# A graph network on one core: projecting before summing in the three hops

### What does this kernel compute?

```python
h = relu(layernorm(x))
for i in range(3):
    h = h * out_norm[:, None]
    h = segment_sum(h[src], dst)
    h = h * in_norm[:, None]
    h = h @ W[i] + b[i]
    if i < 2: h = relu(h)
x = x + h
h = relu(layernorm(x))
for l in range(2):                       # edges and self loops
    g = (h @ W_att[l]).reshape(n, 4, 64)
    alpha = leaky_relu((g * att_src).sum(-1)[src] + (g * att_dst).sum(-1)[dst])
    w = softmax of alpha over the edges of each dst
    h = segment_sum(w * g[src], dst) + b_att[l]
    if l == 0: h = relu(h)
out = x + h
```

### What does the change do?

Summing over edges and projecting commute, so each table now holds rows already projected by the hop's weights. W[0] is applied in the preparation, to rows that are centred and rectified but not yet scaled; the row scales are applied to the table's blocks afterwards. W[1] and W[2] are applied between the hops, as a projection was before. After hop 3 there is no convolution projection: the sums become the result by a scale and the addition of x, and the attention projection follows tile by tile, with the layer scales applied at its eviction in groups of tiles. The biases of hops 2 and 3 are put into the accumulators as their starting value, times the square root of the in-degree; the sign of the residual row is reversed. Accumulators before attention are cleared by VectorE instead of GpSimd, evictions of projections move to ScalarE, part of x is read back during hop 3, and the column sums of the attention weights are taken inside earlier loops.

```diff
+XE = 4
+STAGE = (NT - XE * TB) * C
+GROUPS = [(0, 2), (2, 7)] + [(a, a + 7) for a in range(7, 49, 7)]
...
+                if k == HOPS - 1:
+                    sp.wait_ge(table_stored, 16 * NI * HOPS)
+                    for q in range(XE):
+                        x_rows(q, x_early, 0)
...
+            sp.wait_ge(products_done, CR + HOPS * S)
+            for q in range(XE, NI):
+                x_rows(q, x_late, XE * TB)
+            sp.dma_start(x_late[0:NREST, NFULL - XE * TB, :], x[NFULL * P:N, :]).then_inc(row_block_in[NI], 16)
...
+            for t in range(NT):
+                pool.wait_ge(ln_stats, t + 1)
+                pool.nop(nofuse=True)
+                nc.gpsimd.tensor_scalar(xa[:, t, :], xa[:, t, :], stat3[:, t, 0:1], 0.0, ALU.add, ALU.max
+                                        ).then_inc(x_ready, 1)
...
+            def clear(k):
+
+                pool.wait_ge(norm_sq, 2)
+                pool.wait_ge(binit_in, 16 * (k + 1))
+                for t in range(0, NT):
+                    if k:
+                        pool.wait_ge(nb_ready, NT + t + 1)
+                    else:
+                        pool.wait_ge(summed, t + 1)
                     pool.nop(nofuse=True)
-                    nc.gpsimd.tensor_copy(acc[:, bass.ds(i * AW, AW)], zrow[:, :]).then_inc(acc_clear, 1)
+                    nc.gpsimd.tensor_scalar(acc[:, t * AW:t * AW + C], binit[:, :], sdeg[:, t:t + 1], None, ALU.mult
+                                            ).then_inc(acc_clear, 1)
 
...
-            pool.wait_ge(stored, 16 * NI)
-            clear(HOPS)
...
-            act.wait_ge(x_in, 16 * 8)
-            for t in range(NT):
-                link(nc.scalar.activation(scrap, xa[:, t, :], ACT.Copy, scale=1.0 / C, accum_out=stat3[:, t, 0:1]))
-                link(nc.scalar.activation(scrap, xa[:, t, :], ACT.Square, scale=-1.0,
-                                          bias=stat3[:, t, 0:1], accum_out=stat3[:, t, 1:2]))
-            nc.scalar.copy(t1[:, 2:3], stat3[:, 0, 0:1]).then_inc(ln_stats, 1)
+            act.wait_ge(consts, 2)
+            link(nc.scalar.copy(t1[:, 1:2], ones[:, 0:1]))
+
+            base = chain[0]
+
+            def copy_rows_T(m, t):
+
+                act.wait_ge(rows_T, m * NT + t + 1)
+                past(act, projected, m * NT + t - 1)
+                nc.scalar.copy(aT[:, (t % 2) * C:(t % 2 + 1) * C], pso[t % 2][:, 0:C]).then_inc(rows_T_copied, 1)
+
+            for s in range(NT + 4):
+                t = s
+                if t < NT:
+                    if t % TB == 0:
+                        act.wait_ge(row_block_in[t // TB], 16)
+                    if t == NFULL:
+                        act.wait_ge(row_block_in[NI], 16)
+                        act.wait_ge(pads_set, 6)
+                    nc.scalar.activation(scrap[:, (t % 2) * C:(t % 2 + 1) * C], xa[:, t, :], ACT.Copy, scale=-1.0 / C,
+                                         accum_out=stat3[:, t, 0:1]).then_inc(act_chain, 1)
+                t = s - 1
+                if 0 <= t < NT:
+                    act.wait_ge(act_chain, base + t + 1)
+                    nc.scalar.activation(scrap[:, (2 + t % 2) * C:(3 + t % 2) * C], xa[:, t, :], ACT.Square,
+                                         bias=stat3[:, t, 0:1], accum_out=stat3[:, t, 1:2]).then_inc(ln_stats, 1)
+                t = s - 3
+                if 0 <= t < NT:
+                    copy_rows_T(0, t)
+                t = s - 4
+                if 0 <= t < NT:
+                    act.wait_ge(projected, t + 1)
+                    nc.scalar.copy(xa[:, t, :], main[2 + t % 2][:, 0:C]).then_inc(staged, 1)
+            chain[0] += NT
 
             def root(dst_, n):
                 act.wait_ge(norm_in, n)
                 nc.scalar.activation(dst_, dst_, ACT.Sqrt).then_inc(norm_sq, 1)
 
-            root(rstd[:, :], 1)
-            root(onorm[:, :], 2)
-            act.wait_ge(norm_ready, 1)
-            for t in range(NT):
-                nc.scalar.activation(xa[:, t, :], xa[:, t, :], ACT.Relu, scale=rstd[:, t:t + 1],
-                                     bias=nbias[:, t:t + 1]).then_inc(ln_rows, 1)
+            root(norms[:, :], 1)
...
+            def evacuate(m, t, width, scale):
+
+                i, j = t // TB, t % TB
+                if j == 0:
+                    act.wait_ge(table_stored, 16 * (NI * m + max(i - 1, 0)))
+                    if m >= HOPS:
+                        past(act, tv_read, (m - HOPS) * NI + i - 1)
+                act.wait_ge(projected, m * NT + t + 1)
+                nc.scalar.activation(staged_rows(m, i, j, width), main[t % 2][:, 0:width], ACT.Copy, scale=scale
+                                     ).then_inc(staged, 1)
+
...
+            def rectify_centred(t):
+
+                act.wait_ge(stat_ready, t + 1)
+                nb_free(3, t)
+                nc.scalar.activation(nb_of(t), sums_of(t), ACT.Relu, scale=-1.0, bias=stat3[:, t, 0:1]
                                      ).then_inc(nb_ready, 1)
 
-            for k in range(HOPS - 1):
-                if k == 0:
-                    root(inorm[:, :], 3)
-
-                def tiles(i, last):
-
-                    act.wait_ge(table_stored, i * 16 + (16 * (NI * (k + 1)) - 16))
-                    for j in range(TB):
-                        if not (last and j + 2 >= TB):
-                            feed_sums(k, i * TB + j + 2, (j + 2) % TB)
-                        act.wait_ge(proj_read, 2 + k * NT + i * TB + j + 1)
-                        nc.scalar.activation(staged_rows(i, j, C), tmp[:, (j % 2) * C:(j % 2 + 1) * C], ACT.Relu,
-                                             scale=onorm[:, bass.ds(i * TB + j, 1)]).then_inc(staged, 1)
-
-                act.wait_ge(added, 4 + (k + 1) * S)
-                for j in range(2):
-                    feed_sums(k, j, j)
-                for i in range(0, NI - 1):
-                    tiles(i, False)
-                tiles(NI - 1, True)
-            act.wait_ge(added, 4 + HOPS * S)
-            for i in range(0, NI):
-                for j in range(TB):
-                    feed_sums(HOPS - 1, i * TB + j, j)
-
-            root(rstd[:, :], 4)
-            act.wait_ge(norm_ready, 2)
-            def feed(m, ready, scaled):
-
-                for i in range(0, NI):
-                    for j in range(TB):
-                        t = i * TB + j
-                        act.wait_ge(ready[0], ready[1] + t + 1)
-
-                        act.wait_ge(rows_T, CR + m * NT + t + (0 if j == 0 else -1))
-                        to, a = nb[:, (j % 2) * C:(j % 2 + 1) * C], acc[:, bass.ds(t * AW, C)]
-                        if scaled:
-                            nc.scalar.activation(to, a, ACT.Relu, scale=rstd[:, bass.ds(t, 1)],
-                                                 bias=nbias[:, bass.ds(t, 1)]).then_inc(nb_ready, 1)
-                        else:
-                            nc.scalar.activation(to, a, ACT.Relu).then_inc(nb_ready, 1)
-
-            feed(HOPS, (mid_ready, 0), True)
+            rectify_centred(0)
+            rectify_centred(1)
+            copy_rows_T(3, 0)
+            for t in range(NT):
+                if t + 2 < NT:
+                    rectify_centred(t + 2)
+                if t + 1 < NT:
+                    copy_rows_T(3, t + 1)
+                for g in range(len(GROUPS)):
+                    if GROUPS[g][0] == t:
+                        root(rstd[:, GROUPS[g][0]:GROUPS[g][1]], 3 + g)
+                        act.wait_ge(norm_ready, g + 1)
+                evacuate(3, t, PW, rstd[:, t:t + 1])
+
...
+            pe.wait_ge(wc_in, 16)
+            for i in range(NH):
+                hist(i, i + 1)
+                if i == 1:
+                    pe.wait_ge(chunks_ready, 1)
+                    nc.tensor.matmul(main[0][:, 0:KB * NT], ones[:, :], cmpf, start=True, stop=True)
+                    nc.tensor.matmul(main[1][:, 0:KB * NT], ones[:, :], cmpl, start=True, stop=True
+                                     ).then_inc(counts_sum, 1)
+                for t in (2 * i - HIST_LEAD, 2 * i + 1 - HIST_LEAD):
+                    if t >= 0:
+                        turn(0, t)
+                    if t >= 1:
+                        multiply(0, t - 1, wc, C)
             nc.tensor.matmul(psad[:, 0:NT], zero_b, zero_b[:, 0:NT], start=False, stop=True,
                              skip_group_check=True).then_inc(hist_done, 1)
+            for t in range(2 * NH - HIST_LEAD, NT):
+                turn(0, t)
+                multiply(0, t - 1, wc, C)
+            multiply(0, NT - 1, wc, C)
 
...
+            pe.wait_ge(staged, NT)
             for k in range(HOPS):
                 conv(k)
                 pe.wait_ge(added, 4 + (k + 1) * S)
-                pe.wait_ge(w_in, 32 * (k + 1))
-                project(k, wc, C)
+                if k < HOPS - 1:
+                    pe.wait_ge(wc_in, 16 * (k + 2))
+                    project(k + 1, wc, C)
...
```

(204 more changed lines are left out.)

383 lines of the change are left out of this document (178 added, 205 removed).

### Where does the old version spend its time?

One profiled execution on the slowest core, in us unless ns is written; L12 is line 12 of the kernel. 1 busy time (PEld: TensorE's weight loads), 2 busy tenths in 40 slices (PEclk: granted clock), 3 DMA queues, 4 the chain that ended last, 5 costly groups with the idle time before them and its releaser, 6 DMA issues.

```text
span 5872.2 us, 108831 instructions
## 1 busy us (share of the span) xinstructions
PE 4049.2 (69%) x15164; PEld 2684.9 (46%) x15164; DVE 3860.2 (66%) x12735; ACT 2134.0 (36%) x6977; POOL 4060.7 (69%) x4342
## 2 busy tenths in 40 slices
PE   6666666766666667666666668877787577777773
PEld 5434444544444444444444455554454344545442
DVE  7655555555555555555555757777777767777777
ACT  5000000100000002000000158888888288888883
POOL 2777777567777765777777047777775577777775
PEclk9877777777777778777777878888888878888886
DMA  3343333333333333333333234444443344444444
GB/s 114 108 112 106 106 106 106 94 105 106 106 106 106 106 94 106 106 106 106 106 106 106 93 102 110 110 109 110 110 110 88 99 110 110 109 110 110 110 109 143
DMA packets 311842, 627.31 MB, mean 107 GB/s; under 512 B 87063, under 2 KB 182511, under 8 KB 311182
## 3 DMA queue, kind: packets, MB, share of 16 engines
q0 software_dynamic: 192928, 530.18, 31.9%
q1 hardware_dynamic: 111902, 88.77, 4.8%
q10 hardware_dynamic: 6384, 1.39, 0.2%
HBM read 573.49 MB, written 47.33 MB: 106 GB/s over the span
## 4 chain that ended last, share of the span: by engine, by line
PE 34%; DVE 19%; DMA 18%; issue 12%; POOL 11%; DVEq 3%; ACT 3%; SPq 0%; POOLq 0%; ACTq 0%
PE main L878 21%; DMA ring<-conv_tab,csrc 14%; DVE acc L1200 7%; POOL ring L597 6%; PE main L1006 6%; POOL ring L607 3%; DMA ring<-attn_tab,sidx 3%; PE main L898 3%; DVEq L1200 2%; DVE ring L1501 2%; PE pso L925 1%; POOL ring L632 1%; DVE ad L1395 1%; DVE tmp L1250 1%; PE pso L890 1%
## 5 line engine op out<-in xcount | busy, mean ns | idle before, releaser
L597 POOL DMA_INDIRECT ring<-conv_tab,csrc x2346 | 2224.3, 948 | 751.4 <-issue 452.8
L1200 DVE TENSOR_TENSOR acc<-acc,main 128x257 f32 (+1 forms) x4160 | 1769.9, 425 | 1366.4 <-PE main L878 963.0
L878 PE MATMUL main<-ring,oh 128*128 x4992 | 1926.7, 547 | 1063.5 <-SPq L430 737.4
L878 PEld LDWEIGHTS main<-ring,oh 128*128 128x128 f32 x4992 | 1264.1, 274 | 1723.3 <-issue 1499.6
L607 POOL DMA_INDIRECT ring<-attn_tab,sidx x1664 | 1601.1, 962 | 526.8 <-issue 370.4
L1006 PE MATMUL main<-ring,oh 128*128 128x264 f32 x3328 | 1239.2, 484 | 111.7 <-ACT ring L773 102.0
L773 ACT ACTIVATE ring<-ring 128x64 f32<-128x64 f32 x3328 | 913.0, 341 | 0.0
L1192 DVE TENSOR_SCALAR oh<-iota,dloc 128x128 f32<-128x128 f32 x2505 | 771.3, 308 | 166.3 <-issue 96.9
L687 ACT ACTIVATE nb<-acc 128x256 f32<-128x256 f32 x147 | 58.0, 404 | 2082.6 <-DVE acc L1200 1982.0
L1006 PEld LDWEIGHTS main<-ring,oh 128*128 128x128 f32 x3328 | 606.6, 224 | 267.7 <-DVE ring L1501 188.2
L751 ACT ACTIVATE oh<-iota,dloc 128x128 f32<-128x128 f32 x1752 | 555.5, 392 | 18.6 <-DMA attn_tab<-oh 18.6
(11 more groups left out here) (214 smaller groups left out, 2740.8 us busy)
## 6 DMA issues: line engine op xcount, KB each, us to landing
ring<-conv_tab,csrc POOLq DMA_INDIRECT x2346, 2.7
ring<-attn_tab,sidx POOLq DMA_INDIRECT x1664
attn_tab<-oh SPq DMA_DIRECT2D x14, 910.0 KB, 4.2
conv_tab<-oh SPq DMA_DIRECT2D x14, 896.0 KB, 4.0
ring<-attn_tab SPq DMA_DIRECT2D x14, 896.0 KB, 4.8
flag_room<-start_rows SPq DMA_DIRECT2D x424, 8.0 KB
flag_room<-end_rows SPq DMA_DIRECT2D x424, 8.0 KB
conv_tab<-acc SPq DMA_DIRECT2D x7, 896.0 KB, 4.0
```

The source lines that it names most:

```text
L597: pool.indirect_dma_start(ring3[:, c % U, 0:C], None, conv_tab[k], bass.IndirectOffsetOnAxis(ap=csrc[:, c:c + 1], axis=0)).then_inc(gather ...
L878: nc.tensor.matmul(main[s % 4][:, 0:C + 1], oh[:, (s % OHR) * P:(s % OHR + 1) * P], ring[:, bass.ds(at, C + 1)], start=True, stop=True).th ...
L1200: nc.vector.tensor_tensor(a, a, main[k][:, 0:width], ALU.add).then_inc(added, 1)
```

### What were the times without the change?

| | before |
|---|---|
| median of 3 runs | 5875.16 us (5873.2 to 5883.34) |
| profiled execution | 5874.06 us, span 5872.2 us |
| TensorE busy | 4049.2 us (69%) |
| VectorE busy | 3860.2 us (66%) |
| ScalarE busy | 2134.0 us (36%) |
| GpSimd busy | 4060.7 us (69%) |
| gathers of the hops | 2346, 2224.3 us busy on GpSimd |

### Did it help?

Run time went down by 2.3%.

| | before | after |
|---|---|---|
| median | 5874.18 us (4 runs, 5871.84 to 5883.34) | 5735.24 us (4 runs, 5731.71 to 5745.21) |
| ratio | | 0.9767, interval 0.9754 to 0.9779 |
| span of the profiled execution | 5872.2 us | 5743.4 us |
| TensorE busy | 4049.2 us | 3964.7 us |
| VectorE busy | 3860.2 us | 3730.1 us |

The account below looks back on a forecast made before the run. Row gathers pace the hops, unchanged; between them TensorE or VectorE limits the projections. Terms -125 - 28 - 4 + 32 + 3 = -122 us, from 5875 to 5753 us, 8 times in 10 between 5710 and 5795 us.

Parts of the forecast that it names:

- 75 to 85 us for what would be left: Between hop 3 and the first attention gather: one projection remains, 75 to 85 us instead of some 210, about -125 us.
- The projection in the preparation costs 32 us: Preparation: projecting the raw rows mostly can't hide beside the histogram; less the normalisation that disappears, about +32 us.
- 66 us of TensorE work: Preparation: a 49-tile projection at full granted clock, six matrix records a tile, costs TensorE about 66 us.
- the deduction: Preparation: 24.2 us of ScalarE normalisation after the histogram disappears; seven VectorE scalings and the last eviction partly replace it.
- The passes after hops 1 and 2 already run at TensorE's pace: Boundaries after hops 1 and 2: already at TensorE's pace, so about -2 us each at best.
- Between the attention layers VectorE is the limit; moving the eviction and the small copies gives 28 us: Between attention layers: 21.0 us of eviction moves to ScalarE, most of 12.9 us of copies goes, about -28 us.
- The hops and the clearing don't change: Gathers pace the hops, left alone; VectorE's accumulator clearing before attention hides behind the first sixteen gathers.
- The 3 us set down for column sums and x rows: Column sums inside the attention loop and x loads inside hop 3: about +3 us.

### Why was the prediction right, and where it was not?

The kernel went from 5874.2 to 5735.2 us, 139 us faster; the forecast was 122 us faster, with a range that held the time. Two of its steps were wrong in kind, the preparation and the passes after hops 1 and 2; their errors went opposite ways.

**The main cause of the outcome.** The stretch between the last gather of hop 3 and the first of attention shrank from 217.6 to 79.0 us. It was natural to think of this as one projection fewer. Measured, that is the smaller part. With a projection pass put back there, the changed kernel took 5791.1 us, 56 us more. With the projection kept in the kernel before, but the addition of x and the layer statistics left out of its loop, that kernel took 5809.2 us instead of 5872.2 and the stretch shrank by 64.4 us. The loop had seven VectorE instructions and VectorE set it at 2.33 us a tile; without them TensorE set it at 1.09. So of 138.6 us, 55.8 are the pass, 64.4 are the epilogue that had made it twice as slow, and 18.4 us are left. No run isolates these; among them are the 8 us in which VectorE had waited for and formed the column sums with nothing else under way (3381.9 to 3390.1 us). In the changed kernel the residual and the statistics still exist, but need no product: 457, 424 and 169 ns make 1.05 us a tile on VectorE, beside TensorE's work. The forecast had this limit right, and the 79.0 us lie within its 75 to 85 us for what would be left. It fell 14 us short because it took the stretch before for some 210 us instead of 217.6 and subtracted the upper end, 85 us.

**The move by itself gains little or nothing.** The projection taken from there came back in the preparation. With it left out there, the changed kernel took 5687.4 us: it costs 47.9 us, against 55.9 us saved after hop 3. Counted so, moving the product to the other side of the sum brought 8 us; counted with the whole growth of the preparation, 58.4 us, it brought nothing. What it made possible, an attention projection fed straight from the sums and an epilogue free of the product, brought the other 82.8 us after hop 3, though no run tried to take the statistics out of the loop without moving the product; the 33.4 us between the attention layers came where no product moved.

**"The projection in the preparation costs 32 us": wrong, 58.4 us.** The forecast took 66 us of TensorE work, let 13 us of it hide in the idle time beside the histogram, and deducted the 24.2 us of normalisation that disappeared, less about 3 us for the scalings: 53 less 21 us. The larger fault is the deduction, which was not there. In the kernel before, 29.6 us passed between the end of the histogram's work (111.7 us) and the first gather. Now 28.5 us pass from the table load after TensorE's last product (171.2 us) to 199.7: seven scalings take 13.6 us, and the step tables after them 10.8 us, which before ran while ScalarE normalised. So 1.1 us were saved instead of 21. The chain of waits, before and after (start, duration, what):

```profile
109.90 0.06 PE psad L838
...
111.72 24.19 ACT acc L664 x49
135.92 4.66 DMA conv_tab<-acc
```

```profile
169.02 1.74 PE main L944 x8
171.18 1.28 ACT L724
...
175.84 11.70 DVE acc L1228 x6
```

The other fault is smaller: TensorE's part ended 59.5 us later (171.2 against 111.7), not 53. Its make-up is an estimate from the changed kernel's rows. At the pace of the passes between the hops, 1.09 us a tile, 49 tiles are 53 us and not 66. But a low granted clock cost about 15 us on top (rows at the end), and once the histogram was done ScalarE and no longer TensorE set the pace. A stretch of it (the columns are busy time of TensorE, its weight loads, VectorE, ScalarE and GpSimd, with instructions, then granted clock, DMA share, GB/s):

```profile
150.00:160.00 10.00, 10.00 (x43) 6.15 (x42) 0.00 (x0) 10.00 (x43) 7.99 (x8) 1.00 0.00 0
```

TensorE is shown busy throughout, yet its tiles come 1.43 us apart, as ScalarE has two statistics passes and two copies in each: from 148.7 to 167.5 us that is some 5 us for 13 tiles. The three make 73 us, of which about 13 did hide: that part of the forecast held, while the 13 us too many of its 66 and the 20 us of clock and ScalarE that it had not counted partly cancelled by chance.

The changed kernel without this projection started its gathers at 152.5 us, 47 us earlier and not 58, because GpSimd's centring, slowed to 2.01 us an instruction there, then became the limit.

**"The passes after hops 1 and 2 already run at TensorE's pace": wrong, by 10 us each.** They shrank by 12.2 and 11.3 us. TensorE was busy for 35.9 of 40 us, and the forecast took that for its pace, 1.36 us a tile. Yet TensorE waited 0.25 to 0.34 us for ScalarE's feed at every second tile, in a loop: product, VectorE's scale and bias, ScalarE's rectifying copy, ScalarE's feed of a later tile, transpose. Two tiles of the kernel before (start, duration, instruction, and in brackets the wait):

```profile
1162.97 0.44 PE L890 MATMUL pso<-ident,nb 128*128 128x128 f32 x2 [0.34 <-ACT nb L687]
...
1165.70 0.44 PE L890 MATMUL pso<-ident,nb 128*128 128x128 f32 x2 [0.34 <-ACT nb L687]
```

They take 2.73 us. With ScalarE evicting straight from the product, a tile takes 1.09 us and TensorE has no such wait, and 49 times 0.27 us are 13 us. No run changes this loop alone; but the pass after hop 3 of the kernel before, which has no rectifying copy on ScalarE, ran at 1.09 us too once its residual and statistics were left out.

**"Between the attention layers VectorE is the limit; moving the eviction and the small copies gives 28 us": the sum right, 33.4 us, half of it shown.** With the evictions put back on VectorE the kernel took 5749.7 us and the stretch 151.6 instead of 134.8 us. The other 16.6 us, small copies, clearing and block loads together, no run divides.

**"The hops and the clearing don't change": right.** The hops lasted 978 to 983 us before and after, and the x rows that are read during hop 3 cost nothing that can be seen (978.1 us for that hop with them in the run with the pass put back, 978.9 us before). The two attention stages, from first to last gather, took 1053.4 and 1055.5 us before and 1053.0 and 1054.6 us in the run with the pass put back, which has VectorE's clearing too: it is hidden behind the first gathers. The 3 us set down for column sums and x rows were not seen either.

The forecast total was closer than its terms, by chance: 26 us too little cost for the preparation stood against 39 us too little gain in the four other stretches (157 us forecast, 195.5 measured).

### What carries over to other kernels?

A pass in which TensorE is busy 90% of the time may still be set by a loop of waits through two other engines; count the time per tile against a pass with no waits at all. Even 10.00 of 10 us busy hid a pace of 1.43 us a tile that another engine set. Before moving a product, ask what else hangs on it: here the statistics behind the product cost more than the product. And work that hides behind a step comes into the open when that step goes, so deduct a removed step only down to the next chain that ran beside it.

### What did the runs show of the hardware beyond expectation?

**GpSimd slows down beside VectorE's histogram work.** The same instruction, a 128x256 float32 subtract and rectify on GpSimd, lasted 1146 ns on average where VectorE's two-input bf16 comparisons ran with gaps (VectorE busy 12.6 of 20 us), and 2039 ns in the kernel without the first projection, where from 60 to 100 us they ran without a gap (20.0 of 20 us). Groups between 40 and 140 us, the changed kernel, then that one:

```profile
L619 POOL TENSOR_SCALAR acc<-acc,stat 128x256 f32<-128x256 f32 x29 | 33.2, 1146 | 44.9 <-ACT ring L711 44.9
```

```profile
L619 POOL TENSOR_SCALAR acc<-acc,stat 128x256 f32<-128x256 f32 x39 | 79.1, 2039 | 0.5
```

In that same kernel the instruction took 1.13 us while VectorE was idle (121.7 to 129.3 us), and 3.86 us where two of VectorE's 2 us scalings ran until 2.9 us after its start.

The Trainium skill, GPSIMD Engine Reference, section Specifications, says that GpSimd shares its SBUF interfaces with VectorE and contends with VectorE instructions that have two SBUF inputs. The traces agree: the comparisons have two such inputs, and the price beside them was 0.9 us an instruction on average.

**TensorE's granted clock fell in the mixed stretch.** With the histogram alone it was 1.00 from 20 to 110 us, the 2.4 GHz level throughout. With forty 49-column bf16 matmuls alternating with two float32 tiles it averaged 0.71 to 0.84 over 20 us at a time between 20 and 140 us, a mixture of the 2.4 and 1.2 GHz levels, though from 40 us on TensorE was busy in all of every 20 us. Two stretches of the changed kernel after such a burst, columns as above:

```profile
56.00:58.00 2.00, 2.00 (x9) 1.72 (x8) 2.00 (x3) 0.37 (x1) 1.18 (x1) 0.50 0.05 16
70.60:72.70 2.10, 2.10 (x14) 1.84 (x13) 2.10 (x3) 1.21 (x5) 0.80 (x1) 1.00 0.11 31
```

At 0.50, the 1.2 GHz level, the four matmuls of a product start 1.71 us ahead of what follows them; at 1.00 it is 0.87 us, and a burst with its two tiles takes 5.92 us (66.82 to 72.74 us). The 16 bursts and 32 tiles from 39.3 to 148.7 us took 109.4 us, where 16 times 5.92 are 94.7: an estimate from these rows is 15 us of the 58. No run changed the order of the two streams, so which part of it brings the clock down stays open.
